# The first norm's scale and shift in column tiles, the first chunk in two loads, its key tiles side by side

### What does this kernel compute?

```python
mod = (_silu(L0_c) @ L0_wmod).reshape(L0_c.shape[0], 6, 1, -1)
sa, ca, ga, sb, cb, gb = (mod[:, 0], mod[:, 1], mod[:, 2], mod[:, 3], mod[:, 4], mod[:, 5])
ga = (2 * (ga >= 0) - 1) * jnp.maximum(jnp.abs(ga), 0.25)
gb = (2 * (gb >= 0) - 1) * jnp.maximum(jnp.abs(gb), 0.25)
h = _layernorm(x, axis=-1) * (1 + ca) + sa
x = x + ga * attention(h, Wqkv, Wproj, bproj)
h = _layernorm(x, axis=-1) * (1 + cb) + sb
x = x + gb * ffn(h)          # down(silu(gate(h)) * up(h)), integer weights less 128, scaled by row
```

### Which lines change?

The columns of CA and SA are put side by side in a new input `wfront`, cut into four tiles of 128 columns of each (512 KB a tile); each tile has its own load, partial products, sum and copy to `modcol`. The first chunk is loaded, and its statistics and roots are taken, in two halves; the load of the second chunk moves behind those of the query and value weights. The two key tiles of the first chunk are computed side by side, piece by piece of the 512 features, by functions of their own. The turn of the second chunk on TensorE moves from behind V(0, 0) to behind V(0, 1), its statistics and norm on VectorE to behind the keys and the queries. The rows of ones of the first sequence's second group move from GpSimd to ScalarE; those of the second sequence are written on ScalarE head by head between the evacuations, no longer at the start; `own_row` is made on VectorE just before the keys' evacuation. There are 30 warm-up products at the start instead of 39. The core of the diff:

```diff
...
-USES = [("P", 0, CA), ("S", 0, CA), ("P", 0, SA), ("S", 0, SA), ("K", 0, 0), ("K", 0, 1), ("Q", 0, 0), ("V", 0, 0), ("V", 0, 1),
+USES = [("K", 0, 0), ("K", 0, 1), ("Q", 0, 0), ("V", 0, 0), ("V", 0, 1),
...
              ("K", 3, 1): 2, ("V", 3, 0): 6, ("P", 3, CB): 2, ("V", 3, 1): 6, ("P", 3, SB): 2}
-TURN_X = (("V", 0, 0), ("V", 1, 0), ("K", 2, 1))
-SECOND_SPLIT = (("V", 0, 0), ("V", 1, 0), ("Q", 2, 0))
+TURN_X = (("V", 0, 1), ("V", 1, 0), ("K", 2, 1))
+SECOND_SPLIT = (("V", 0, 1), ("V", 1, 0), ("Q", 2, 0))
 VECTOR_SPLIT = 2
-STATS_AT = (None, ("V", 0, 0), ("V", 1, 0))
-NORM_AT = (("K", 1, 0), ("V", 1, 1))
+ONES_AT = [("Q", 0, 0), ("V", 0, 0), ("K", 1, 0), ("K", 1, 1), ("K", 2, 0), ("Q", 2, 0), ("V", 2, 0), ("V", 2, 1)]
+assert len(ONES_AT) == (NG - NHG) * HG
+
+STATS_AT = (("K", 0, 1), ("V", 0, 1), ("V", 1, 0))
+NORM_AT = (("Q", 0, 0), ("K", 1, 0), ("V", 1, 1))
...
     wmod_sb, at_wmod = place("wmod_sb", [P, 2, KT, D], FP32)
+    front_sb, _ = place("front_sb", [P, KT, KT, 2 * P], FP32, at=at_wmod)
...
             sp.dma_start(xin[:, ch % 2, :, :], x[ch]).then_inc(x_loaded[ch % 2], 16)
+        def load_front(jt):
+            sp.dma_start(front_sb[:, jt, :, :], wfront[:, jt, :, :]).then_inc(front_loaded[jt], 16)
+
         def load_mod(n):
-            wait(sp, use_done, USE_AT[next(use for use in USES if use[0] == "P" and use[2] == n - 2)] + 1 if n >= 2 else 0)
-            sp.dma_start(wmod_sb[:, n % 2, :, :], wmod[n]).then_inc(wmod_loaded[n % 2], 16)
+            if n in (GA, GB):
+                sp.wait_ge(front_done, KT)
+            else:
+                sp.wait_ge(use_done, USE_AT[next(use for use in USES if use[0] == "P" and use[2] == n - 2)] + 1)
+            sp.dma_start(wmod_sb[:, n % 2, :, :], wmod[n - GA]).then_inc(wmod_loaded[n % 2], 16)
...
             sp.dma_start(w_raw[:, part, :, :], (wk, wq, wv)[part]).then_inc(w_loaded[part], 16)
+        sp.dma_start(xin[:, 0, 0:CT // 2, :], x[0][:, 0:CT // 2, :]).then_inc(first_half_loaded, 16)
         sp.dma_start(cond_in[:, :, :], cT).then_inc(c_loaded, 16)
-        load_x(0)
-        load_mod(CA)
-        load_mod(SA)
+        sp.dma_start(xin[:, 0, CT // 2:CT, :], x[0][:, CT // 2:CT, :]).then_inc(x_loaded[0], 16)
+        load_front(0)
         load_w(KINDS.index("K"))
-        load_x(1)
+        for jt in range(1, KT):
+            load_front(jt)
...
         load_w(KINDS.index("V"))
-        load_mod(GA)
+        load_x(1)
...
         restack_queries(sp, 0, range(1))
+        load_mod(GA)
...
             return mm
+        def front_partial(jt):
+
+            pe.wait_ge(front_loaded[jt], 16)
+            wait(pe, front_out, jt)
+            for kt in range(KT):
+                rows = slice(HD * kt, HD * (kt + 1))
+                mm = pe.matmul(M[rows, 0, 0:2 * P], cond[:, kt, :], front_sb[:, jt, kt, :], start=True, stop=True, tile_position=(0, HD * kt))
+            mm.then_inc(front_done, 1)
+
+        def front_sum(jt):
+
+            pe.wait_ge(front_out, jt + 1)
+            wait(pe, front_ready, jt)
+            for n in (CA, SA):
+                mm = pe.matmul(M[:, 1, n * B:(n + 1) * B], partial[:, n, jt * P:(jt + 1) * P], quarter[:, 0:B], start=True, stop=True)
+            mm.then_inc(front_summed, 1)
+
+        def first_keys_high(kt):
+
+            pe.wait_ge(hT_hi_ready, kt + 1)
+            for i in range(NHG):
+                for w in (w_hi, w_lo):
+                    pe.matmul(A[:, i, :], w[0][:, kt, i * P:(i + 1) * P], hT_hi[0][:, kt, :], start=(kt == 0 and w is w_hi), stop=False)
+
+        def first_keys_low(kt):
+
+            pe.wait_ge(hT_lo_ready, kt + 1)
+            for i in range(NHG):
+                mm = pe.matmul(A[:, i, :], w_hi[0][:, kt, i * P:(i + 1) * P], hT_lo[0][:, kt, :], start=False, stop=(kt == KT - 1))
+                if kt == KT - 1:
+                    mm.then_inc(use_done, 1)
+
...
             if n in (GA, GB):
+                pe.wait_ge(own_row_ready, 1)
...
                 if kind == "K":
-                    keys_high(n, range(KT // 2 if USES[n] == ("K", 0, 1) else 0, KT), rounds)
-                    if USES[n] == ("K", 0, 0):
-
-                        wait(pe, bank_free[(n + 1) % 2], (n + 1) // 2)
-                        keys_high(n + 1, range(KT // 2), rounds)
+                    keys_high(n, range(KT), rounds)
...
         pe.wait_ge(consts_ready, 1)
-        keep_clock(24, M[:, 0, 0:P])
+        keep_clock(18, A[:, 0, 0:P])
         pe.wait_ge(cond_ready, 1)
-        pe.wait_ge(selectors_ready, 2)
-        keep_clock(9, M[:, 0, 0:P])
+        pe.wait_ge(selectors_ready, 1)
+        keep_clock(6, A[:, 0, 0:P])
+        front_partial(0)
+        keep_clock(2, A[:, 0, 0:P])
+        front_sum(0)
+        keep_clock(4, A[:, 0, 0:P])
+        front_partial(1)
+        turn_x(0, range(KT))
+        front_sum(1)
+        pe.wait_ge(w_hi_ready[0], 1)
+        pe.wait_ge(w_lo_ready[0], 1)
+        first_keys_high(0)
+        front_partial(2)
+        first_keys_high(1)
+        front_sum(2)
+        front_partial(3)
+        first_keys_low(0)
+        front_sum(3)
+        first_keys_low(1)
+        first_keys_high(2)
+        first_keys_high(3)
+        first_keys_low(2)
+        first_keys_low(3)
...
             for i, use in enumerate(uses):
-                project(USE_AT[use])
-                if use in (("P", 0, CA), ("S", 0, CA)):
-                    keep_clock(2, M[:, 0, 0:P])
-                if use == ("P", 0, SA):
-                    turn_x(0, range(2))
-                if use == ("S", 0, SA):
-                    turn_x(0, range(2, KT))
-                    keep_clock(2, M[:, 0, 0:P])
+                if use[:2] != ("K", 0):
+                    project(USE_AT[use])
...
         nc.scalar.activation(cond[:, :, 0:B], cond_in[:, :, :], ACT.Silu).then_inc(cond_ready, 1)
-        for g in range(NHG, NG):
-            nc.scalar.activation(k_stack[g // NHG][STACK:FULL, g % NHG, :, :],
-                                 ones[STACK:FULL, 0:1].unsqueeze(2).broadcast_to([MROWS, HG, SEQ]), ACT.Copy).then_inc(late_ones_ready, 1)
+        def ones_rows(g, heads):
+
+            nc.scalar.activation(k_stack[g // NHG][STACK:FULL, g % NHG, heads, :],
+                                 ones[STACK:FULL, 0:1].unsqueeze(2).broadcast_to([MROWS, heads.stop - heads.start, SEQ]),
+                                 ACT.Copy).then_inc(late_ones_ready, 1)
+
+        ones_rows(1, slice(0, HG))
+
+        def front_piece(jt):
+
+            act.wait_ge(front_done, jt + 1)
+            nc.scalar.activation(partial[:, :, jt * P:(jt + 1) * P], M[:, 0, 0:2 * P].rearrange("p (n t) -> p n t", n=2),
+                                 ACT.Copy).then_inc(front_out, 1)
...
         def split_x(ch, tiles):
-            if ch == 0:
-                for n in (CA, SA):
-                    wait_evacuated(act, ("S", 0, n))
-
...
                 b = ch // (NCH // B)
+                if ch == 0:
+                    act.wait_ge(front_ready, kt + 1)
...
                 nc.scalar.activation(ctx_hi[:, g % 2, at], ctx_home(g)[:, at], ACT.Copy).then_inc(ctx_hi_ready, 1)
-        for use in uses_of(0)[:4]:
-            evacuate(USE_AT[use])
+        front_piece(0)
         high_w(0)
-        split_x(0, range(KT))
+        front_piece(1)
+        split_x(0, range(2))
+        front_piece(2)
+        front_piece(3)
+        split_x(0, range(2, KT))
...
         for ch in range(NCH):
-            for use in uses_of(ch)[4 if ch == 0 else 0:]:
+            for use in uses_of(ch):
                 evacuate(USE_AT[use])
+                if use in ONES_AT:
+                    n = ONES_AT.index(use)
+                    ones_rows(NHG + n // HG, slice(n % HG, n % HG + 1))
...
         def stats_x(ch, tiles=range(CT)):
-            dve.wait_ge(x_loaded[ch % 2], 16 * (ch // 2 + 1))
-
-            wait(dve, rstd_ready, ch)
+            if ch == 0 and tiles[-1] < CT - 1:
+                dve.wait_ge(first_half_loaded, 16)
+            else:
+                dve.wait_ge(x_loaded[ch % 2], 16 * (ch // 2 + 1))
+
+            wait(dve, rstd_ready, ch + 1 if ch > 0 else 0)
...
                 last = nc.vector.bn_stats(stats[:, i, :], xin[:, ch % 2, i, :])
-            if tiles[-1] < CT - 1:
-                return
             link(last)
-            for i in range(CT):
+            for i in tiles:
...
         def norm_x(ch, tiles=range(CT)):
-            dve.wait_ge(rstd_ready, ch + 1)
+            dve.wait_ge(rstd_ready, ch + 2 if tiles[-1] == CT - 1 else 1)
...
                 last.then_inc(xn_ready, 1)
+
+        def front_columns(jt):
+
+            dve.wait_ge(front_summed, jt + 1)
+            for n in (CA, SA):
+                last = nc.vector.tensor_scalar(modcol[:, n, jt, :], M[:, 1, n * B:(n + 1) * B], 1.0 if n == CA else 0.0, None, ALU.add)
+            last.then_inc(front_ready, 1)
...
                                     ALU.subtract).then_inc(w_lo_ready[part], 1)
+        def high_x(ch, kt):
```

(94 more changed lines are left out.)

### Where does the old version spend its time?

The page is one execution under the profiler, slowest core; times in us unless marked ns, Lnnn a source line. Parts: engine busy times, 40 slices in busy tenths (PEclk is TensorE's granted clock), DMA queues, the critical chain, the costliest instruction groups (busy, mean ns, idle before and its releaser), DMA issues.

```text
span 198.2 us, 4467 instructions; the slowest of 8 cores (196.2 to 198.2 us)
## 1 busy us (share of the span) xinstructions
PE 185.0 (93%) x1418; PEld 146.5 (74%) x1418; DVE 133.6 (67%) x263; ACT 94.4 (48%) x139; POOL 103.3 (52%) x95
## 2 busy tenths in 40 slices
PE   5999799997999999999979999998999989999990
PEld 5977489987767998786846656665676779999980
DVE  5462995879978488597869997979963884111123
ACT  3954732431941662352478477665647054412320
POOL 7920059024570449049379889999963233222212
PEclk9999999999999999999999999999999999999999
DMA  4999967999968398999978810792000000000003
GB/s 49 309 323 318 337 256 170 226 184 329 250 169 322 71 235 176 251 302 318 241 207 269 200 25 2 261 324 107 3 0 5 0 2 3 0 0 5 0 0 112
DMA packets 8920, 31.53 MB, mean 159 GB/s; under 512 B 2112, under 2 KB 3648, under 8 KB 7104
## 3 DMA queue, kind: packets, MB, share of 16 engines
q1 hardware_dynamic: 6192, 24.39, 41.5%
q10 hardware_dynamic: 1680, 4.21, 7.1%
q0 software_dynamic: 1024, 2.62, 5.7%
HBM read 22.82 MB, written 0.52 MB: 118 GB/s over the span
## 4 chain that ended last, share of the span: by engine, by line
PE 72%; DVE 7%; issue 6%; DMA 5%; POOL 4%; ACT 3%; ACTq 1%; DVEq 0%; POOLq 0%
PE S L744 8%; PE A L603 7%; PE S L590 7%; PE M L655 5%; PE M L754 5%; PE A L485 5%; DMA k_stack<-stage 5%; PE M L561 5%; PE A L476 3%; PE A L619 3%; PE A L477 3%; PE A L478 3%; PE S L470 3%; PE A L496 3%; POOL hT_lo L1232 2%
## 5 line engine op out<-in xcount | busy, mean ns | idle before, releaser
L1002 DVE TENSOR_REDUCE half_max<-M 128x1 f32<-128x512 f32 x64 | 42.1, 687 | 12.1 <-PE M L561 11.1
L1281 POOL TENSOR_TENSOR psum<-probs 128x1024 f32<-128x1024 f32 x15 | 35.7, 2389 | 5.1 <-ACT probs L917 3.8
L917 ACT ACTIVATE probs<-S 128x1024 f32<-128x1024 f32 x32 | 31.2, 1024 | 13.9 <-PE S L590 12.2
L561 PE MATMUL M<-k_stack,q_stack 96*128 96x512 f32 x64 | 26.0, 427 | 2.8 <-DVE half_max L1002 1.7
L590 PEld LDWEIGHTS S<-q_stack,k_stack 104*128 104x128 f32 x128 | 16.6, 190 | 5.4 <-issue 5.2
L590 PE MATMUL S<-q_stack,k_stack 104*128 104x256 f32 x128 | 19.6, 293 | 0.7 <-ACT probs L917 0.6
L1081 DVE TENSOR_SCALAR_CACHE_REDUCE ffn_w_r<-ffn_int 128x704 fp32r<-128x704 uint32 x24 | 20.1, 880 | 0.0
L603 PE MATMUL A<-probs,v 128*32 128x256 f32 x256 | 18.4, 385 | 0.6 <-issue 0.6
L744 PEld LDWEIGHTS S<-xs,ffn_w_r 128*128 128x128 f32 x144 | 18.3, 190 | 0.6
L744 PE MATMUL S<-xs,ffn_w_r 128*128 128x256 f32 x144 | 18.6, 282 | 0.0
L476 PE MATMUL A<-w_hi,hT_lo 128*128 128x256 f32 x64 | 18.2, 284 | 0.0
(11 more groups left out here) (141 smaller groups left out, 385.3 us busy)
## 6 DMA issues: line engine op xcount, KB each, us to landing
wmod_sb<-wmod SPq DMA_DIRECT2D x6, 1024.0 KB, 10.7
xin<-x SPq DMA_DIRECT2D x4, 1024.0 KB, 8.7
k_stack<-stage SPq DMA_DIRECT2D x28, 128.0 KB, 4.9
ffn_int<-wg ACTq DMA_DIRECT2D x1, 2816.0 KB, 16.0
ffn_int<-wu SPq DMA_DIRECT2D x1, 2816.0 KB, 12.3
ffn_int<-wd SPq DMA_DIRECT2D x1, 2816.0 KB, 13.7
k_stack<-stage POOLq DMA_DIRECT2D x16, 128.0 KB, 4.8
wp_raw<-wproj SPq DMA_DIRECT2D x1, 1024.0 KB, 7.5
```

Of the source, the lines that this page charges most:

```text
L561: pe.matmul(M[:, n % 2, :], q_stack[b][0:STACK, hg, h, qt * P:(qt + 1) * P], k_stack[b][0:STACK, hg, h, half * BANK:(half + 1) * BANK], st ...
L917: nc.scalar.activation(probs[:, u % PSLOTS, :, :].rearrange("p h t -> p (h t)"), S[:, u % 2 * 2:u % 2 * 2 + 2, :].rearrange("p h t -> p (h ...
L1002: nc.vector.tensor_reduce(half_max[:, g, h, qt, half:half + 1], M[:, n % 2, :], AX.X, ALU.max).then_inc(max_done, 1)
L1281: nc.gpsimd.tensor_tensor(psum2[:, j % 2, :, :], probs[:, 2 * j % PSLOTS, :, :], probs[:, (2 * j + 1) % PSLOTS, :, :], ALU.add).then_inc(p ...
```

### How long did it take before?

| | |
|---|---|
| median of 3 runs | 201.24 us (199.84 to 201.78) |
| the profiled execution: own time | 199.78 us |
| its span, slowest of 8 cores | 198.2 us (196.2 to 198.2 over the cores) |
| TensorE (PE) busy | 185.0 us, 93% |
| VectorE (DVE) busy | 133.6 us, 67% |
| ScalarE (ACT) busy | 94.4 us, 48% |
| GpSimd (POOL) busy | 103.3 us, 52% |
| granted TensorE clock, mean of a core | 0.992 to 1.000 |

### What did the forecast say?

It took the load queue, then key work, then VectorE's chain to bound the kernel; 5 us at the keys become 1 us on that chain, perhaps 1.5 on TensorE: 201.24 - 1.3 = 199.9 us, range 198.0 to 202.1.

### Faster or slower?

Change in run time: +5.9%.

| | before | after |
|---|---|---|
| median | 201.51 us (4 runs) | 213.57 us (4 runs, 212.32 to 215.91) |
| ratio | | 1.0588, 95% interval 1.0497 to 1.0679 |
| spans of the 8 cores | 196.2 to 198.2 us | 204.8 to 214.3 us |
| granted clock, mean of a core | 0.992 to 1.000 | 0.955 to 0.998 |

What follows compares the result with a forecast made beforehand.

Steps and rivals of the forecast that it cites:

- The kernel first waits for the load queue: At the start, where the change acts: the kernel waits for the load queue, then for work on the keys.
- the first tile is used 2 us earlier: First norm's tables: the first column tile usable about 2 us earlier, key work overlapping the loads of the others.
- The key tiles are done near 22 us: First chunk's two key tiles: estimated from the load landings to be done near 22 us, some 5 us earlier.
- The query products start at about 23.6: Behind the keys: query products wait for their weights and a free bank until about 23.6 us.
- the strongest way to a slower kernel: own_row's copy ahead of the keys' evacuation holds the bank 1.5 to 2 us; kernel 202.2 us; over 1% slower given 0.15.
- The second chunk is turned near 32.2, and its split starts 1 us earlier: After 8.6 us of query and value products: turn near 32.2 instead of about 33.2, VectorE's split 1 us earlier, ending near 38.1.
- The removed warm-up products lie off the chain: At the start: removed warm-up products, like the ones rows in pieces, lie off the chain of waits.
- The sum: Whole kernel: the terms sum to a gain of 1.3 us, 201.24 - 1.3 = 199.9 us.
- TensorE is busy for 24.71 of 25 us from 50 to 75, so what starts earlier lasts: From 50 to 75 us TensorE is almost always busy, so an earlier start there should last to the end.

### Why was the prediction wrong?

The forecast was 199.9 us (198.0 to 202.1), a small gain; the kernel takes 213.6, or 212.6 without its longest run. The main cause of the loss is that the second chunk reaches ScalarE's scaling and VectorE's split 8.4 us later than before, at 42.4 instead of 34.0 us on a core at full clock, and that the waits which this opens let TensorE's clock fall to half on most cores. Keeping TensorE busy in the waits, with nothing moved, brought the kernel to 208.9 us: 3.7 to 4.7 us of the loss are clock. The rest is order, and part of it was taken back: with the copy of own_row early, the second chunk turned behind the first value tile, the first gate's table loaded ahead of the restacking and the waits filled, seven of eight cores took 200.1 to 201.5 us, where all cores took 204.5 us or more with the waits filled alone, and 196.2 to 198.2 before the change. The kernel with all of this still took 207.8 us, since one core met half clock elsewhere, and the 3 to 4 us that the seven cores still lack were not taken apart.

- **"The kernel first waits for the load queue", and the first tile is used 2 us earlier.** The premise was not in the trace. On six of the eight cores of the kernel before, the first table's products waited for no load: they stood behind 33 warm-up products, which ran from 2.15 to 12.20 us on the core that I read. The first tile's products started 0.9 us earlier (11.22 against 12.12), and between 10.3 and 13.5 us over the cores.
- **"The key tiles are done near 22 us."** Missed. The first key product did start 1.6 us earlier (18.85 against 20.45), but the last ended near 28.0, later than the 27.3 of before. I took the landings of the loads as the limit. But the loads of all four tiles were issued by 5.2 us and landed at most 12.2 us later, so by 17.4, and the third and fourth tile's partial products started at 19.95 and 21.98, behind key products in TensorE's program order; and each tile passes TensorE, ScalarE, TensorE, VectorE, ScalarE and VectorE before its key product. With the two tiles' products moved ahead of key products, the keys ended 1.1 us sooner after the first tile's products (14.6 instead of 15.6 us). How the rest of the missing 5 us divides over that path stays open.
- **"The query products start at about 23.6."** Missed by 7.7 us: 31.3. Two tiles that run side by side also end side by side, so their two banks are evacuated after the last product instead of one in the shadow of the other: TensorE's wait there was 0.13 us before the change, on the core that I read, and still 1.67 with the copy of own_row out of the way. In front of that evacuation stood the copy of own_row, 2.37 us long, from 28.01 to 30.38; GpSimd's subtraction ran from 27.33 to 30.29 beside it. The Trainium skill (SBUF — State Buffer, Who interferes with whom) has a VectorE copy in a two-port mode block until GpSimd's instruction ends, if that was issued first. The two ends agree, 0.1 us apart on all eight cores, as do those of the early copy, which took 3.43 us beside GpSimd's fill; in which mode the copy ran is not shown. I had named this copy as the strongest way to a slower kernel and priced the hold at 1.5 to 2 us. The hold was 1.7 us (a wait of 3.35 against 1.67); the price left out what it does to the clock. With the copy early the kernel took 210.0 us, 2.6 to 3.5 less, and with the waits filled in both kernels the copy was worth only 1.0.
- **"The second chunk is turned near 32.2, and its split starts 1 us earlier."** Missed: turned from 40.0, split 8.4 us later. (The 34.00 that the forecast calls the split's start is ScalarE's scaling; VectorE's split began at 34.88 and now at 43.25, later by the same 8.4.) On a core at full clock the 8.4 us are 3.9 of the queries' late start (0.7 the keys' later end, 1.5 the two banks handed over at once, 1.7 the copy), 2.9 of the second value tile that now comes first, and the remaining 1.6 on ScalarE, whose evacuation of that value tile waits 2.7 us while it issues the query rows' transfers. Turning it early again moved the split forward and gained nothing (213.95 us), since the last of these transfers then ran behind three loads of 1 MB and took 9.2 to 11.7 us over the cores. With the copy early as well the transfer took 9.3 to 13.2 us and the kernel 211.4, and with one of the three loads moved ahead 7.5 to 8.6 us and 208.9.
- **"The removed warm-up products lie off the chain."** Missed. The sum went by durations at full clock, and no term priced a fall. On core 1 TensorE was busy for 0.60 of 4 us ahead of the first tile, and ran at half clock from 14 to 20 us. Its other holes, 3.3 us behind the keys and those before the maxima, did the same at 34 and 62 us. With twelve more products at the start and others in the later waits, only one core met half clock before 160 us.
- **"TensorE is busy for 24.71 of 25 us from 50 to 75, so what starts earlier lasts."** The mechanism held with the other sign: what starts 8.4 us late still ends 6.6 to 8.6 us late (204.8 against 196.2 to 198.2 us), and TensorE was busy for 23.08 us of that stretch.

### What carries over to other kernels?

Loading in smaller pieces made only the first piece earlier here; the end was set by the last piece's path through the engines' program order. So look first whether the products behind a load wait for it at all, and write that path down instruction by instruction before counting the landing as the limit. Side by side saves a wait at the front and hands two banks over at once at the back: look at what the next product needs from the evacuating engine, and at what stands ahead of it there. And a hole of some microseconds in TensorE's work cost more than its length here, where the slowest of eight cores sets the time, so price each new wait twice, as itself and as a stretch at half clock.

### What did the runs show of the hardware?

- The same program, at the same place, kept its clock on some cores and lost it on others: behind the hole at the keys, cores 3 and 7 of the changed kernel stayed at 1.00 and the other six had a stretch at or near 0.5 within 28 to 41 us. The kernel's time is that of the slowest core.
- A load of 4 KB landed 6.3 us after its issue when it was second on SyncE's queue, behind a load of 512 KB, and 2.2 us when it was first (core 3 in both kernels; 4.3 to 6.4 against 1.6 to 2.2 over the cores). It carries the condition vector, without which no table product can start.
- A VectorE copy of 128x128 that stood beside a GpSimd instruction issued before it ended 0.1 us after that instruction, on every core: it took 2.37 us beside the weight subtraction and 3.43 us beside a fill.
- A transfer of 64 KB issued on ScalarE's queue took 9.3 to 13.2 us over the eight cores with three loads of 1 MB issued shortly before it on SyncE's queue, and 7.5 to 8.6 us with two; another queue was no way around them.
